# Starting a decoder kernel: first product's waits, the place of the query weight's series, and the order of VectorE's queue

## The edit

- TensorE's first product waits for its own two loads alone; the identity and the constants (ones, digits) have semaphores of their own, waited for at the first transpose and at the first key sum.
- The fold of the query weight is cut in two and stands behind the key phase, with its copies on ScalarE; the load of Wff1, which overwrites the weight it reads, follows Wo's.
- The context's transposes and products run two tiles behind the keys' in TensorE's and ScalarE's queues; VectorE takes a tile's key scores ahead of normalising context, one tile behind. The last context copies are laid between the first key exponentials on ScalarE.
- VectorE takes key features ahead of the first tile's square sums, and normalises the first input tile only ahead of the first attention output. The first four key exponentials stand ahead of the first tile's squares on ScalarE.

```diff
@@ -160,7 +160,7 @@
         ld_x_all, ld_ctx, ld_kT, ld_qT, ld_proj, ld_vec, ld_wk, ld_wq, ld_wv, ld_kvx, ld_wo, ld_d, ld_x = (
             sem(n) for n in ("ld_x_all", "ld_ctx", "ld_kT", "ld_qT", "ld_proj", "ld_vec", "ld_wk", "ld_wq", "ld_wv",
                              "ld_kvx", "ld_wo", "ld_d", "ld_x"))
-        consts_zero, consts = sem("consts_zero"), sem("consts")
+        consts_zero, ident_ready, ones_ready = sem("consts_zero"), sem("ident_ready"), sem("ones_ready")
         g_ps, g_ready = sem("g_ps"), sem("g_ready")
         x_ready, xT_ps, xT_sb = sem("x_ready"), sem("xT_ps"), sem("xT_sb")
         c_ready, cT_ps, cT_sb = sem("c_ready"), sem("cT_ps"), sem("cT_sb")
@@ -224,10 +224,10 @@
                 sp.dma_start(xlnc[:, i, :], a["vecs"][XLN_G + i, :].rearrange("(c p) -> p c", p=P),
                              allow_slow_non_contiguous=True).then_inc(ld_d, 16)
             sp.dma_start(wff2, split(a["Wff2"])).then_inc(ld_d, 16)
-            sp.wait_ge(g_ps, 2)
-            sp.dma_start(wff1, split(a["Wff1"])).then_inc(ld_d, 16)
             sp.wait_ge(gk_ps, TILES)
             sp.dma_start(wo_raw, split(a["Wo"])).then_inc(ld_wo, 16)
+            sp.wait_ge(g_ps, 4)
+            sp.dma_start(wff1, split(a["Wff1"])).then_inc(ld_d, 16)
             sp.wait_ge(c_ready, TILES)
             for dst, name in ((w2, "W2"), (wox, "Wox")):
                 sp.dma_start(dst, split(a[name])).then_inc(ld_d, 16)
@@ -279,15 +279,15 @@
             for i in range(2):
                 pool.dma_start(projblk[i * DH:(i + 1) * DH, i * DH:(i + 1) * DH], a["projT"]).then_inc(ld_proj, 16)
             pool.affine_select(out=ident[:], in_=ident[:], compare_op=ALU.not_equal, fill=1.0, base=0,
-                               pattern=[[-1, P]], channel_multiplier=1).then_inc(consts, 1)
+                               pattern=[[-1, P]], channel_multiplier=1).then_inc(ident_ready, 1)
             pool.dma_start(vecs[:], a["vecs"].rearrange("v d -> (v d)").partition_broadcast(P)
                            .rearrange("p (v d) -> p v d", d=D)).then_inc(ld_vec, 16)
             for i in range(4):
                 pool.dma_start(keyblk[32 * i:32 * i + 32, SQ * i:SQ * i + SQ],
                                a["K1T" if i % 2 == 0 else "K2T"]).then_inc(ld_vec, 16)
             pool.iota(digits[:], pattern=[[1, TOPK]], base=0, channel_multiplier=0,
-                      allow_small_or_imprecise_dtypes=True).then_inc(consts, 1)
-            pool.memset(ones, 1.0).then_inc(consts, 1)
+                      allow_small_or_imprecise_dtypes=True).then_inc(ones_ready, 1)
+            pool.memset(ones, 1.0).then_inc(ones_ready, 1)
 
             pool.wait_ge(kmax_own, 1)
             pool.partition_all_reduce(gmax[:, 1:2], gmax[:, 0:1], P, RMAX).then_inc(kmax_all, 1)
@@ -315,35 +315,41 @@
         def _(act):
             act.sem_inc(sc_sb, FREE)
 
-            act.wait_ge(g_ps, 1)
-            for c in range(DC):
-                ins = act.activation(gk[:, c, :], ps[:, c, :], ACT.Copy, scale=DN)
-            ins.then_inc(g_ready, 1)
+            def folded_copy(w, c):
+                act.wait_ge(g_ps, 2 * w + c + 1)
+                act.activation((gq if w else gk)[:, c, :], ps[:, c, :], ACT.Copy, scale=DN).then_inc(g_ready, 1)
+
+            def context_copy(t):
+                act.wait_ge(cT_ps, t + 1)
+                if t:
+                    act.wait_ge(c_ps, t)
+                act.activation(xnT[:, 0:2 * D], ps[:, 2, 0:2 * D], ACT.Copy).then_inc(cT_sb, 1)
+
+            def keys_values_copy(t):
+                act.wait_ge(c_ps, t + 1)
+                act.activation(kT[:, 2 * t:2 * t + 2, :], ps[:, 3, 0:2 * P].rearrange("p (c k) -> p c k", c=2), ACT.Copy)
+                act.activation(vx[:, 2 * t:2 * t + 2, :], ps[:, 3, 512:512 + 2 * DH].rearrange("p (c k) -> p c k", c=2),
+                               ACT.Copy).then_inc(c_sb, 1)
+
+            folded_copy(0, 0)
+            folded_copy(0, 1)
             act.wait_ge(xT_ps, 1)
             for i in range(2):
                 act.activation(Tf[:, (6 + i) * INNER:(7 + i) * INNER], ps[:, 2 + i, :], ACT.Copy).then_inc(xT_sb, 1)
-            act.wait_ge(g_ps, 2)
-            for c in range(DC):
-                ins = act.activation(gq[:, c, :], ps[:, c, :], ACT.Copy, scale=DN)
-            ins.then_inc(g_ready, 1)
 
             for t in range(TILES):
                 act.wait_ge(k_ps, t + 1)
                 if t:
                     act.wait_ge(kd_ready, t)
                 act.activation(k_squares, ps[:, 0, :], ACT.Square).then_inc(k_sq, 1)
-                act.wait_ge(cT_ps, t + 1)
-                if t:
-                    act.wait_ge(c_ps, t)
-                act.activation(xnT[:, 0:2 * D], ps[:, 2, 0:2 * D], ACT.Copy).then_inc(cT_sb, 1)
-                act.wait_ge(c_ps, t + 1)
-                act.activation(kT[:, 2 * t:2 * t + 2, :], ps[:, 3, 0:2 * P].rearrange("p (c k) -> p c k", c=2), ACT.Copy)
-                act.activation(vx[:, 2 * t:2 * t + 2, :], ps[:, 3, 512:512 + 2 * DH].rearrange("p (c k) -> p c k", c=2),
-                               ACT.Copy).then_inc(c_sb, 1)
-
-            def key_exp(b):
+                if t > 1:
+                    context_copy(t - 2)
+                    keys_values_copy(t - 2)
+            context_copy(TILES - 2)
+
+            def key_exp(first, end):
                 act.wait_ge(gmax_neg, 1)
-                for t in range(b * TPB, (b + 1) * TPB):
+                for t in range(first, end):
                     act.activation(kf[:, t, :], kf[:, t, :], ACT.Exp, bias=gmax[:, 2:3]).then_inc(kf_exp, 1)
 
             def turned_keys_copy(b, c):
@@ -564,10 +570,17 @@
                 expert_scores(t)
                 exponential(t + 1, 0)
 
+            folded_copy(1, 0)
+            key_exp(0, 1)
+            keys_values_copy(TILES - 2)
+            context_copy(TILES - 1)
+            key_exp(1, 2)
+            folded_copy(1, 1)
+            keys_values_copy(TILES - 1)
+            key_exp(2, 4)
             squares(0)
-            key_exp(0)
             feature_exp(0)
-            key_exp(1)
+            key_exp(4, 8)
             turned_keys_copy(0, 0)
             turned_keys_copy(0, 1)
             key_values_copy(0, 0)
@@ -785,16 +798,16 @@
                                   hid[:, 1, :].unsqueeze(2).to_broadcast([P, H, DH]),
                                   ALU.subtract).then_inc(kd_ready, 1)
 
-            normalise(0)
             for t in range(TILES):
-                if t < TILES - 1:
-                    normalise(t + 1)
                 key_scores(t)
+                if t:
+                    normalise(t - 1)
 
             dve.wait_ge(kd_ready, TILES)
             dve.tensor_reduce(gmax[:, 0:1], kmax, AX.X, ALU.max).then_inc(kmax_own, 1)
             dve.wait_ge(kmax_all, 1)
             dve.tensor_scalar(gmax[:, 2:3], gmax[:, 1:2], -1.0, None, ALU.mult).then_inc(gmax_neg, 1)
+            normalise(TILES - 1)
 
             def key_features(b):
                 for t in range(b * TPB, (b + 1) * TPB):
@@ -1149,12 +1162,10 @@
                 expert_queries(t)
                 maximum(t + 1, 0)
 
-            dve.wait_ge(cT_ps, TILES)
-            normalised_input(0)
+            key_features(0)
             square_sums(0)
             feature_max(0)
             feature_shift(0)
-            key_features(0)
             dve.wait_ge(ks_ps, 1)
             dve.tensor_copy(ksum[:], ps[:, 2, :]).then_inc(ks_sb, 1)
             dve.drain()
@@ -1166,6 +1177,8 @@
                             ps[DH:P, 2, :].rearrange("p (c n) -> p c n", c=PAIRS)[:, :, DH:P]).then_inc(kv_sb, 1)
             dve.wait_ge(kvo_ps, 2)
             dve.tensor_copy(wo[:, 4:8, :].rearrange("p c d -> p (c d)"), ps[:, 1, :]).then_inc(kvo_sb, 1)
+            normalised_input(0)
+            dve.drain()
             out1_begin(0)
             out1_end(0)
             elu_parts(0)
@@ -1364,15 +1377,10 @@
                 return ins
 
 
-            pe.wait_ge(consts, 3)
-            def folded(w, loaded):
-                pe.wait_ge(loaded, 16)
-                if w:
-                    pe.wait_ge(g_ready, w)
-                for c in range(DC):
-                    for p in range(PAIRS):
-                        ins = pe.matmul(ps[:, c, p * P:(p + 1) * P], wT[:, w, p, c * P:(c + 1) * P], projblk,
-                                        start=True, stop=True)
+            def folded(w, c):
+                for p in range(PAIRS):
+                    ins = pe.matmul(ps[:, c, p * P:(p + 1) * P], wT[:, w, p, c * P:(c + 1) * P], projblk,
+                                    start=True, stop=True)
                 ins.then_inc(g_ps, 1)
 
             def tile_rows(slot, t, w):
@@ -1382,7 +1390,10 @@
                 return ins
 
             pe.wait_ge(ld_proj, 32)
-            folded(0, ld_kT)
+            pe.wait_ge(ld_kT, 16)
+            folded(0, 0)
+            folded(0, 1)
+            pe.wait_ge(ident_ready, 1)
             pe.wait_ge(x_ready, 1)
```

(36 more changed lines are left out.)

## What the kernel has to compute

```python
def _softmax_kernel_feats(data, proj, is_query):
    dn = 1.0 / jnp.sqrt(jnp.sqrt(jnp.float32(data.shape[-1])))
    ratio = 1.0 / jnp.sqrt(jnp.float32(proj.shape[0]))
    data_dash = jnp.einsum('bnhd,md->bnhm', data * dn, proj)
    diag = jnp.sum(jnp.square(data), axis=-1, keepdims=True) * (dn * dn) / 2.0
    mx = jnp.max(data_dash, axis=-1, keepdims=True) if is_query else jnp.max(data_dash)
    return ratio * (jnp.exp(data_dash - diag - mx) + EPS_KERN)
...
# linear attention
qf = _softmax_kernel_feats(q, proj, True)
kf = _softmax_kernel_feats(k, proj, False)
kv = jnp.einsum('bnhm,bnhd->bhmd', kf, v)
num = jnp.einsum('bnhm,bhmd->bnhd', qf, kv)
den = jnp.einsum('bnhm,bhm->bnh', qf, jnp.sum(kf, axis=1))
...
# cross attention and gated part, on the layernormed context cn and input xn
kv = cn @ Wkv
k, v = (kv[..., :DIM_HEAD], kv[..., DIM_HEAD:])
attn = jax.nn.softmax(jnp.einsum('bhid,bjd->bhij', q, k), axis=-1)
out = out + jax.nn.silu(gate) * h @ Wff2
...
# experts: top 10 of pairwise key sums, rows gathered, gelu of dot products, weighted sum
h = jnp.einsum('bsd,bshkd->bshk', x, w_down)
out = jnp.einsum('bshk,bshkd->bsd', jax.nn.gelu(h, approximate=False) * scores, w_up)
```

## Where the time went without the edit

| what | value |
|---|---|
| median of 3 runs | 1444.07 us (1439.72 to 1447.5) |
| profiled execution, its own time | 1441.37 us |
| its span | 1439.6 us |
| granted TensorE clock, mean | 0.954 |
| TensorE busy | 1216.1 us, 84% |
| VectorE busy | 983.5 us, 68% |
| ScalarE busy | 703.6 us, 49% |
| GpSimd busy | 642.0 us, 45% |

### Profiler output for the unedited kernel

One profiled execution on the slowest core, in us unless ns is written; L12 is line 12 of the kernel. 1 busy time (PEld: TensorE's weight loads), 2 busy tenths in 40 slices (PEclk: granted clock), 3 DMA queues, 4 the chain that ended last, 5 costly groups with the idle time before them and its releaser, 6 DMA issues.

```text
span 1439.6 us, 23937 instructions
## 1 busy us (share of the span) xinstructions
PE 1216.1 (84%) x7630; PEld 892.3 (62%) x7630; DVE 983.5 (68%) x4037; ACT 703.6 (49%) x1308; POOL 642.0 (45%) x658
## 2 busy tenths in 40 slices
PE   4996898888889999899999999999999888754554
PEld 3552574565567667767776786677667766643443
DVE  5653232446876997698769877986997697478454
ACT  1223123433444776477647755764686476723100
POOL 1000000000054657465646545654666465777775
PEclk9998998998999999999999999999999999987777
DMA  9102010000054656455646545654665465766775
GB/s 353 52 22 99 0 48 1 1 5 15 1 147 129 184 162 216 134 172 153 191 139 171 154 145 167 180 158 134 182 168 159 131 177 150 205 198 190 203 203 171
DMA packets 68289, 196.89 MB, mean 137 GB/s; under 512 B 12273, under 2 KB 23889, under 8 KB 67538
## 3 DMA queue, kind: packets, MB, share of 16 engines
q0 software_dynamic: 51536, 169.06, 40.9%
q1 hardware_dynamic: 15362, 22.23, 4.4%
q10 hardware_dynamic: 1280, 4.20, 1.2%
HBM read 189.15 MB, written 2.10 MB: 133 GB/s over the span
## 4 chain that ended last, share of the span: by engine, by line
PE 52%; DVE 23%; ACT 10%; issue 5%; DMA 4%; POOL 3%; DVEq 2%; SPq 0%; POOLq 0%; ACTq 0%
PE ps L1334 17%; PE ps L1622 9%; PE ps L1363 6%; PE ps L1582 6%; DVE nmx L968 5%; DVE region L808 5%; ACT T L483 4%; PE ps L1357 3%; DMA region<-in_table,experts 3%; PE ps L1604 3%; POOL region L308 3%; DVE T L1010 2%; ACT L483 2%; DVE topi L1018 2%; ACT T L489 2%
## 5 line engine op out<-in xcount | busy, mean ns | idle before, releaser
L308 POOL DMA_INDIRECT region<-in_table,experts x640 | 635.5, 993 | 688.9 <-issue 438.7
L1622 PE MATMUL ps<-region 128*128 128x256 f32 x1260 | 317.1, 404 | 74.4 <-DVE region L829 42.8
L1622 PEld LDWEIGHTS ps<-region 128*128 128x128 f32 x1260 | 247.4, 202 | 151.8 <-ACT region L446 53.7
L808 DVE CUSTOM_DVE_ANT_0 region<-region,xc 128x256 f32<-128x256 f32 x640 | 236.4, 421 | 64.9 <-DMA region<-in_table,experts 61.8
L968 DVE TENSOR_REDUCE nmx<-ps 128x1 f32<-128x1024 f32 x128 | 156.4, 1222 | 100.2 <-PE ps L1582 97.1
L489 ACT ACTIVATE T<-ps 128x1024 f32<-128x1024 f32 x128 | 130.2, 1017 | 134.8 <-PE ps L1363 134.7
L1363 PE MATMUL ps<-ident,T 128*128 128x128 f32 x1088 | 149.8, 283 | 39.2 <-ACT T L483 38.4
L446 ACT ACTIVATE region<-ident,hdot 128x128 f32<-128x128 f32 x560 | 173.3, 389 | 15.7 <-DVE hdot L818 15.7
L1363 PEld LDWEIGHTS ps<-ident,T 128*128 128x128 f32 x1088 | 120.9, 144 | 96.2 <-ACT T L483 58.0
L483 ACT ACTIVATE T<-ps,nmx 128x1024 f32<-128x1024 f32 x128 | 142.4, 1112 | 67.0 <-DVE nmx L968 65.8
L1582 PE MATMUL ps<-kT,T 64*128 64x512 f32 x256 | 147.7, 657 | 27.4 <-ACT T L483 18.3
(11 more groups left out here) (203 smaller groups left out, 1608.9 us busy)
## 6 DMA issues: line engine op xcount, KB each, us to landing
region<-in_table,experts POOLq DMA_INDIRECT x640, 3.7
qT_swap<-T ACTq DMA_DIRECT2D x16, 256.0 KB, 3.4
w2ox<-in_ctx SPq DMA_DIRECT2D x1, 2048.0 KB, 14.2
region<-in_Wff SPq DMA_DIRECT2D x1, 2048.0 KB, 10.8
vecs<-in_vecs POOLq DMA_DIRECT2D x1, 1152.0 KB, 8.0
T<-in_x SPq DMA_DIRECT2D x1, 1024.0 KB, 5.6
region<-in_WkT SPq DMA_DIRECT2D x1, 1024.0 KB, 8.3
T<-in_Wk SPq DMA_DIRECT2D x1, 1024.0 KB, 10.3
```

The source lines that it names most:

```text
L308: pool.indirect_dma_start(rows[:, slot, :], None, a["table"], bass.IndirectOffsetOnAxis(experts[:, g * TOPK + i:g * TOPK + i + 1], 0)).the ...
L808: ins = dve.tensor_tensor_reduce(rows[:, slot, 0:D], rows[:, slot, 0:D], xc[:], 1.0, 0.0, ALU.mult, ALU.add, hdot[:, j:j + 1])
L1622: pe.matmul(expert_sum, rows[:, slot, 0:P], rows[:, slot, D:2 * D], start=False, stop=(j == NE - 1), skip_group_check=True).then_inc(rows_ ...
```

## Measured

New time over old: 0.9889, so faster.

The changed kernel takes 1427.66 us (median of 4 runs, 1426.45 to 1431.04) beside 1444.78 us for the kernel before (median of 4 runs: the three of the table of before and one more); the ratio is 0.9889, with a 95% interval of 0.9857 to 0.9922. The profiled execution's span is 1424.7 us, 14.9 us under the 1439.6 us before.

A forecast was written before the change was run, and what follows sets the result against it. TensorE sets the pace in the key phase and is kept waiting before and behind it. Key sums 13 us earlier plus 2.5 us of slow clock give 15 to 16 us: 1428.5 us, range 1421 to 1437.

The forecast's parts named there:

- its sum: Whole kernel: 13 us from the earlier key sums plus 2.5 us from their matmuls, 15 to 16 us.
- The head: Ahead of the key phase: first fold runs from about 10 to 17 us, transposes and copies end near 21.
- the limit behind it: Early key phase: VectorE finishes context statistics at 28.48 us, so the second tile's scores wait until about 32.5.
- joint product of all parts: Between key phase and turns: key sums start 13 us earlier, with no separate price per part.
- the wait for the maximum: Behind the key phase: query fold and last two context pairs fill it; four exponentials end near 106 us.
- The step that was off: Between key phase and key sums: last key product ends near 90.5 us, query products near 112.4.
- The clock term: At the key sums: their 48 matmuls took 23.23 us, slow clock at the start; about 2.5 us go.
- The other side: Key phase: scores ahead of normalising delay each context transpose 2 us, stalling TensorE every tile: 1444 us; no separate chance.

The follow-up runs named there:

- second series: The changed kernel, unedited, timed again beside the kernel before: 1427.87 us beside 1443.74, ratio 0.9893 (0.9874 to 0.9913).

## Looking back

### Why the prediction was right

The prediction said 1428.5 us, faster; 1427.66 was measured. That the two lie 0.8 us apart is in part luck: its sum gave 15 to 16 us, the profiled spans differ by 14.9, the medians by 17.1, and the medians of a second series by 15.9.

**What sets the result.** The main cause is VectorE's wait for the first tile's input rows, which stood ahead of the key features. Putting back VectorE's old order in the changed kernel brought 1442.51 us beside 1442.2 of the kernel before: the whole gain gone, with the key phase still 13.5 us early. VectorE's new order alone, in the kernel before, gave 1430.14 us, 12.1 under the kernel before beside it; the single wait, put back alone in the changed kernel, cost 10.9 us. An earlier key phase alone brings nothing because of SyncE's queue: the load of those rows stands there behind four others. In the kernel before:

```profile
104.08 0.37 SPq L230 DMA_DIRECT2D T<-in_Wo  x1
...
110.06 0.49 SPq L240 DMA_DIRECT2D xn<-in_x  x1
...
125.51 9.50 PE L1334 MATMUL ps<-region,out_buf 128*128 128x512 f32 x16 [10.60 <-DVE region L802]
```

The first of the four, Wo, waited there for the last key scores, which ended at 104.07. In the changed kernel Wo goes out at 90.22, but Wff1, which now stands behind it, waits for the second half of the query fold, which ends at 102.63: the four loads ahead of the rows start at 102.66, and the rows' own load is issued at 110.69. So the key phase ends 13.9 us earlier, and this load is issued 0.6 us later. In the three other profiles with the moved fold and an early first product Wff1 also goes out 0.03 us after the fold, and the rows' load 8.0 to 8.2 us behind it. No run moves Wff1 behind the rows, so what that would bring is not shown; the rows' place in memory is free once the last context tile is transposed, at 100.6 and 100.8 us. With the early key phase and the old order of VectorE the rows' load was issued at 112.46 and landed 8.5 us later, when the key scores had long been there. Each engine follows a queue of its own, and the only ties are semaphores, as the Trainium skill says ("Trainium Architecture — The Big Picture", in "Inside one NeuronCore"); the trace agrees: VectorE sat 22.4 us behind that wait with the key scores finished, ahead of features that never read the rows.

**The head.** The prediction took 12 us out of the head: the first product no longer waits for constants it does not read, and the query fold leaves its place ahead of the keys. Measured: first product 18.28 to 9.69 us, first key product 33.07 to 20.31. It takes both: with the fold left in its place the first key product came at 32.73, as TensorE then waited for the query weight, and with the first product's old wait put back at 27.08. It named the limit behind it correctly too: context statistics until 28.5, then one stall (1.58 and 1.19 us measured), the last key product 13.6 us earlier (13.9 measured).

**What the head is worth.** The prediction counted on the key sums starting 13 us earlier, as a joint product of all parts; they start 12.1 earlier (125.51 to 113.39). It gave no price to each part, and a price by parts would mislead: the earlier start with the moved fold is worth 0 without VectorE's new order and some 3.5 us with it (ratios 0.9893 for the whole change and 0.9917 for VectorE's order alone, with intervals that overlap). Beside the kernel with VectorE's order alone the last key product ends 14.7 us earlier (104.96 to 90.23), the key sums start only 3.6 us earlier (116.96 to 113.39): between the two, where the last context pairs and the query fold now stand, it takes 23.2 us against 12.0. So the fold and the context pairs did not only fill the wait for the maximum, as the prediction has it; that stretch grew by 11 us. And without the early first product the moved fold costs: 1435.24 us against 1430.14, of which the profiles show 1.6 (key sums at 118.57 against 116.96); the cause of the rest stays open.

**The step that was off.** The key sums start 1 us later than predicted, and the term is the work between key phase and key sums (query fold, the last two context pairs, query products): 21.9 us in the prediction (90.5 to 112.4), 23.2 measured. In the trace the transposes of the seventh context pair wait 2.92 us for VectorE, which normalises that pair only after the last key scores. The first half of the fold behind them takes 2.97 us at a mean granted clock of 0.64, the second half 1.95 at 1.00. The prediction names neither the wait nor this slower half, and no run tells what each of them cost.

**The clock term.** The prediction took 2.5 us for the slow clock at the start of the 48 products (key sums and key-value parts); 23.23 us became 20.8, and with the 12.1 us of the earlier start that makes 14.5 of the 14.6 us by which the turns begin earlier. Windows of the kernel before (span; busy us of TensorE, its weight loads, VectorE, ScalarE, GpSimd; granted clock; DMA share; GB/s):

```profile
120.00:125.00 5.00, 0.00 (x0) 0.00 (x0) 4.77 (x8) 1.91 (x2) 0.00 (x0) 0.51 0.00 0
125.00:130.00 5.00, 4.49 (x6) 1.91 (x7) 0.46 (x1) 3.30 (x4) 0.00 (x0) 0.50 0.00 0
130.00:135.00 5.00, 5.00 (x13) 2.33 (x12) 0.00 (x0) 0.00 (x0) 0.00 (x0) 0.97 0.00 0
```

and of the changed kernel:

```profile
120.00:125.00 5.00, 5.00 (x13) 2.13 (x13) 4.17 (x5) 1.61 (x2) 0.00 (x0) 1.00 0.00 0
125.00:130.00 5.00, 5.00 (x13) 2.25 (x12) 3.39 (x5) 1.02 (x1) 0.00 (x0) 1.00 0.00 0
```

Idle from 114.9 us, the kernel before has a granted clock of 0.50, the lower level of 1.2 GHz, when its key sums begin, and gets 6 products into 5 us; the changed kernel comes straight from the query products, at 1.00 (2.4 GHz), and gets 13. The Trainium skill tells the same ("TensorE: Matmul & The Clock Gate", in "What's actually happening"): "the default state is throttled, and activity releases the throttle". The six edited and repeated kernels agree: where TensorE had waited 8.80 or 12.60 us ahead of them, the 48 products took 23.02 and 22.80 us, and where it had waited at most 1.27 us, 20.8 to 20.9. So the removed wait was worth some 2.4 us more than its length.

**The other side.** The feared stall of TensorE in every tile, from normalising behind the scores, did not come: after the first tiles a tile cost 8.62 + 0.44 us, as before. It was close: the normalised pair for the transposes at 86.16 us was ready at 85.70. The turns shifted as a whole: 14.6 us earlier at their first exponential, 14.9 at the end of the span.

### What to carry to other kernels

Ask of each wait in an in-order queue whether the instructions behind it read what it waits for. The wait that ends last takes the whole gain of everything ahead of it: here two edits that made the key phase end 13.5 us earlier were worth 0 until the wait for a load, and the query steps behind it, were moved off the features' path. And when a load ends a wait, look at when its own queue issues it and what the loads ahead of it wait for, as that may not move with the compute.

### What the runs showed of the hardware that was not expected

- SyncE's queue took 8 us for the four loads ahead of the input rows in the changed kernel, from 102.66 to 110.69 us: issuing W1 took 3.70 us, Wox 3.18, the other two 0.37 and 0.47. The 128 KB of input rows behind them then took 8.5 us more in the kernels that waited for them, while the DMA engines moved 372 GB/s (112 to 120 us, with VectorE's old order back). In the kernel before, the four loads ahead of the rows held 4 MB instead of 5, and took 6 us (104.08 to 110.06).
- The same 32 products of a fold (128 x 128) took 3.81 us at full clock, and from 5.16 to 6.79 us as the first work of a kernel, in eight profiles. A fold that TensorE had reached early, but that then waited 6.28 us for its weight, took 6.01 us: in that kernel the first product's 8 us came to nothing at the first key product (32.73 us, against 32.25 with the old first wait).
